# Products of ones on TensorE in the waits of an attention kernel, and the mean's weights behind the first values

## The edit

Warm_up now reads ones as a 128 x 128 tile, repeated four times along the columns; it can write to the bank of the keys or of the values, and first waits until what was last put into that bank has been read. The first call stays at eight products. Six follow the first spread_stats (there were three there, and one more behind mean_weights). One is new ahead of the first queries, and mean_weights stands behind the first values, with four products behind it. Six more products are put between the last steps of TensorE. On VectorE mean_factors, which waits for mean_weights, moves from behind group_stats(1) to behind query_max(0).

```diff
--- before.py
+++ after.py
@@ -72,7 +72,7 @@
         brow = sb("brow", [P, 2 * HIDDEN])
         brest = sb("brest", [P, 2 * HIDDEN])
         bpiece = sb("bpiece", [P, 2 * HIDDEN])
-        ones = sb("ones", [P, 512], BF16)
+        ones = sb("ones", [P, P], BF16)
         eps = sb("eps", [P, 1])
         half = sb("half", [P, 1])
         minus_half = sb("minus_half", [P, 2])
@@ -492,10 +492,17 @@
                     pe.wait_ge(semaphore, value)
                 held[bank].clear()
 
-            def warm_up(count):
+
+            issued = {"k": 0, "v": 0, "q": 0}
+            last_read = {"k": (k_ps, ksub_ready), "v": (v_ps, vs_ready), "q": (q_ps, qexp_ready)}
+
+            def warm_up(count, which="v"):
+                bank, read = last_read[which]
+                wait(pe, read, issued[which])
                 for n in range(count):
-                    nc.tensor.matmul(v_ps[:, 0, :], ones[:, 0:P], ones[:], start=True,
-                                     stop=True, skip_group_check=True)
+                    nc.tensor.matmul(bank[:, 0, :].rearrange("p (r n) -> p r n", n=P), ones[:],
+                                     ones[:].unsqueeze(1).broadcast_to([P, 4, P]), start=True, stop=True,
+                                     skip_group_check=True)
 
             def spread_stats(g):
                 pe.wait_ge(xmv_ready, g + 1)
@@ -560,7 +567,7 @@
                 for image in range(2):
                     ins = nc.tensor.matmul(
                         banks_[:, image, 0:CHUNKS * HIDDEN].rearrange("p (c n) -> p c n", c=CHUNKS),
-                        ones[rows(image), 0:P],
+                        ones[rows(image), :],
                         bias[rows(image), :].unsqueeze(1).broadcast_to([CHANNELS, CHUNKS, HIDDEN]),
                         start=False, stop=True, skip_group_check=True)
@@ -572,12 +579,14 @@
                 project(k_ps, p, 0)
                 wait(pe, b_ready, 1 if p == 0 else 0)
                 add_bias(k_ps, 0).then_inc(k_done, 1)
+                issued["k"] += 1
 
             def values(p):
                 wait_xn(pe, p)
                 wait(pe, vs_ready, p)
                 project(v_ps, p, 1)
                 add_bias(v_ps, 1).then_inc(v_done, 1)
+                issued["v"] += 1
 
             def queries(p):
                 wait_xn(pe, p)
@@ -587,6 +596,7 @@
                     ins = nc.tensor.matmul(q_ps[:, image, 0:PIX], w_q[rows(image), :], xn[rows(image), p, :],
                                            start=True, stop=True, skip_group_check=True)
                 ins.then_inc(q_done, 1)
+                issued["q"] += 1
 
             def context(p):
                 pe.wait_ge(vs_ready, p + 1)
@@ -635,15 +645,16 @@
                                   else (ve_ready, ROOTS[:p + 1].count("P")))
 
             pe.wait_ge(ones_ready, 1)
-            warm_up(8)
+            warm_up(8, "v")
             spread_stats(0)
-            warm_up(3)
-            mean_weights()
-            warm_up(1)
+            warm_up(6, "v")
             keys(0)
             spread_stats(1)
+            warm_up(1, "v")
             queries(0)
             values(0)
+            mean_weights()
+            warm_up(4, "k")
             keys(1)
             spread_norm(2)
             context(0)
@@ -697,11 +708,15 @@
             values(7)
             folds(6)
             variance(5)
+            warm_up(2, "k")
             outputs(6)
             context(7)
+            warm_up(1, "k")
             folds(7)
             variance(6)
+            warm_up(1, "k")
             outputs(7)
+            warm_up(2, "k")
             variance(7)
 
         @block.vector
@@ -865,12 +880,12 @@
             shift_coefficient(0)
             affine(0)
             group_stats(1)
-            mean_factors()
             group_moments(1)
             key_max(0)
             power_inputs(1)
             key_shift(0)
             query_max(0)
+            mean_factors()
             scale_coefficient(1)
             shift_coefficient(1)
             key_sums(0)
```

## What the kernel has to compute

```python
x = x + layer(group_norm(x, 32 groups))          # the outer norm has no weights

def layer(x, ...):
    res = x
    xn = group_norm(x, gn1_w, gn1_b, 32)
    qkv = einsum('oc,bchw->bohw', qkv_w, xn) + qkv_b      # 3 x 128 rows from 64 channels
    q, k, v = split(qkv)                                  # 8 heads of 16
    q_norm = softmax(q * scale, over pixels)
    k_norm = softmax(k, over the 16 channels of a head)
    context = einsum('bhdn,bhen->bhde', k_norm, v)
    out = einsum('bhde,bhdn->bhen', context, q_norm)
    out = einsum('oc,bchw->bohw', out_w, out) + out_b
    return group_norm(out, gn2_w, gn2_b, 1) + res
```

## The kernel as it stood

| | us |
|---|---|
| median of 3 runs (lowest, highest) | 53.12 (53.08, 53.16) |
| the profiled execution's own time | 53.62 |
| its span | 51.8 |
| TensorE busy | 41.4 |
| VectorE busy | 39.8 |
| ScalarE busy | 34.4 |
| GpSimd busy | 26.5 |

### One profiled run, no edit

How to read it: one execution, slowest core, us unless ns; L and a number is a source line. 1 busy time by engine, 2 the same in 40 slices (tenths; PEclk the granted TensorE clock), 3 DMA queues, 4 the chain that set the end, 5 groups by cost and what they waited for, 6 DMA issues and landing times.

```text
span 51.8 us, 1465 instructions
## 1 busy us (share of the span) xinstructions
PE 41.4 (80%) x496; PEld 28.8 (56%) x496; DVE 39.8 (77%) x118; ACT 34.4 (66%) x114; POOL 26.5 (51%) x62
## 2 busy tenths in 40 slices
PE   0899966914999999998999999989999595766200
PEld 0332544904698688865768858848867484550200
DVE  3007679999770999899999989999998799369430
ACT  4502209559959199479998869799898475963800
POOL 4000420384068000888487899686085899994000
PEclk9999999998555559999999999999999999995555
DMA  0497889920000000000000000000000013201752
GB/s 0 104 279 245 221 297 345 371 96 2 0 0 0 0 0 13 6 0 0 6 0 13 0 0 0 0 0 19 0 0 0 0 40 109 66 0 50 259 197 101
DMA packets 3560, 3.68 MB, mean 71 GB/s; under 512 B 601, under 2 KB 3041, under 8 KB 3553
## 3 DMA queue, kind: packets, MB, share of 16 engines
q1 hardware_dynamic: 2832, 3.15, 18.2%
q10 hardware_dynamic: 720, 0.43, 3.1%
HBM read 2.54 MB, written 1.05 MB: 69 GB/s over the span
## 4 chain that ended last, share of the span: by engine, by line
PE 64%; DVE 17%; ACT 7%; issue 5%; POOL 2%; ACTq 0%; DVEq 0%; POOLq 0%
PE c_ps L599 10%; PE k_ps L553 8%; PE q_ps L587 8%; PE o_ps L620 8%; PE v_ps L553 7%; PE v_ps L497 7%; PE c_ps L611 6%; PE o_ps L513 4%; DVE kmx L796 2%; PE k_ps L561 2%; PE o_ps L630 2%; POOL norm L264 2%; ACT sq_junk L405 2%; ACT fold L397 1%; ACT xn L372 1%
## 5 line engine op out<-in xcount | busy, mean ns | idle before, releaser
L388 ACT ACTIVATE eq<-q_ps,qshift 128x256 f32<-128x256 f32 x16 | 7.4, 470 | 2.1 <-DVE qshift L810 2.1
L290 POOL TENSOR_TENSOR tree<-ek 128x256 f32<-128x256 f32 x6 | 4.3, 724 | 7.6 <-ACT ek L383 7.6
L553 PE MATMUL k_ps<-w_sb,xn 64*128 64x128 f32 x64 | 6.3, 325 | 2.2 <-ACT xn L372 1.8
L264 POOL TENSOR_TENSOR norm<-pow_in,minus_half 128x2 f32<-128x2 f32 x5 | 3.6, 721 | 8.3 <-DVE pow_in L726 8.1
L553 PEld LDWEIGHTS k_ps<-w_sb,xn 64*128 64x128 f32 x64 | 5.1, 216 | 3.1 <-ACT xn L372 2.1
L620 PE MATMUL o_ps<-eq,fold 128*64 128x256 f32 x32 | 5.5, 421 | 1.6 <-ACT fold L397 1.1
L805 DVE TENSOR_REDUCE nqmax<-q_ps 128x2 f32<-128x512 f32 x8 | 5.4, 680 | 1.4 <-PE q_ps L587 1.2
L599 PEld LDWEIGHTS c_ps<-ek,vs 128*64 128x64 f32 x128 | 5.0, 148 | 2.2 <-DVE vs L825 1.0
L587 PE MATMUL q_ps<-xn,w_sb 64*128 64x256 f32 x32 | 6.0, 448 | 0.0
L497 PE MATMUL v_ps<-ones 128*128 128x512 bf16 x12 | 4.9, 556 | 1.4 <-DVE ones L709 1.4
L599 PE MATMUL c_ps<-ek,vs 128*64 128x64 f32 x128 | 5.8, 238 | 0.2
(11 more groups left out here) (84 smaller groups left out, 85.4 us busy)
## 6 DMA issues: line engine op xcount, KB each, us to landing
out_dram<-res SPq DMA_DIRECT2D x8, 128.0 KB, 1.8
xg_sb<-x_dram SPq DMA_DIRECT2D x1, 512.0 KB, 6.1
x_sb<-x_dram SPq DMA_DIRECT2D x1, 512.0 KB, 6.9
xg_sb<-x_dram SPq DMA_DIRECT2D x2, 128.0 KB, 3.4
x_sb<-x_dram SPq DMA_DIRECT2D x2, 128.0 KB, 3.3
xg_sb<-x_dram SPq DMA_DIRECT2D x1, 256.0 KB, 4.2
x_sb<-x_dram SPq DMA_DIRECT2D x1, 256.0 KB, 4.4
w_sb<-weights_dram ACTq DMA_DIRECT2D x1, 192.0 KB, 3.2
```

What stands on the lines that cost most here:

```text
L388: ins = nc.scalar.activation(eq[:, p, image, :], q_ps[:, image, 0:PIX], ACT.Exp, bias=qshift[:, p, image:image + 1], accum_out=qs[:, p, im ...
L553: nc.tensor.matmul(banks_[:, image, chunk * HIDDEN:(chunk + 1) * HIDDEN], xn[rows(image), p, chunk * P:(chunk + 1) * P], w_kv[rows(image), ...
```

## Forecast, written ahead of the run

The prediction took TensorE at half clock as the bound from 12.6 to 19.3 us, with VectorE the limit after the change. It summed 53.1 - 1.2 + 0.3 - 0.4 = 51.8 us, range 50.9 to 53.1 us.

## Measured

The edit saved 2.8% of the run time.

The changed kernel took 51.75 us, the median of four executions (51.60, 51.68, 51.82 and 52.64 us), against 53.14 us for the kernel before in the same comparison (four executions, 53.08 to 53.42 us). The ratio is 0.972, with a 95% interval of 0.967 to 0.977. In a later comparison it was 0.981 (0.976 to 0.985): 51.64 against 52.64 us. The ratios leave out executions more than 1.5% above the fastest of their kernel, and the medians do not.

What follows compares the result with a forecast made beforehand.

Steps and rivals of the forecast that it cites:

- the main mechanism: Front: mean's weights and products of ones fill TensorE's 1.80 us hole, clock stays at 2.4 GHz, VectorE becomes the limit.
- TensorE at full clock saves two thirds of VectorE's idle 1.82 us, 1.2 us: Stretch from 12.6 to 19.3 us: at most 1.82 us saved, 1.2 us taken as dependences remain, passing to the end.
- The moved factors of the mean delay the second pair's scale coefficient by 0.3 us: VectorE, coefficient at 11.11 us: factors ahead of it wait for the weights, so it and keys(1) start 0.3 us later.
- Products of ones in the last waits keep the clock up: 0.4 us: End, clock falling at about 46.7 us: 0.35 us saved in the last outputs, about 0.05 us in the last variance.
- The sum starts from 53.1 us: Whole kernel: 53.1 us as the starting time, from which the savings are taken and to which the delay is added.
- The rival: Front and end: clock falls despite added products, only the later coefficient is left, 53.4 us; slower by over 0.2% had 0.10.

Runs made afterwards that it cites:

- the execution of 55.99 us: Changed kernel with mean_weights and mean_factors in their old places and more products of ones filling the waits; its profiled execution, 55.99 us, others 51.08 to 52.00 us.

## Afterwards

### Why the prediction was right

The main cause of the measured gain is that TensorE's clock no longer falls at the front. The trace of before has a stretch of 6.8 us, from 12.5 to 19.4 us, at half clock (1.2 GHz) with TensorE busy throughout; the trace of the changed kernel has none before 49 us. Taking out only the five products of ones around the first queries and values, with the moved weights left in place, brought the fall back at 13.0 us, for 10.2 us, and the kernel took 52.94 to 54.74 us. On the same chip, a kernel that kept these five and lacked only the six at the end took 51.38 to 51.68 us. In a comparison on another chip, nine of eleven executions of the kernel before had mean granted clocks of 0.88 to 0.94 and took 52.16 to 52.92 us, and the changed kernel's six had 0.99 to 1.00 and took 51.40 to 51.80 us. The change also starts the first products 0.40 us earlier (1.04 instead of 1.44 us), by its smaller tile of ones; that did not keep the clock up, as it fell in three other kernels with that tile. Of the changed kernel's ten executions one took 52.64 us at a recorded clock of 1.00, and no trace shows why.

The Trainium skill, "TensorE: Matmul & The Clock Gate", Part 1, says that the lower level is TensorE's default and that activity releases it; the first eight products of ones, 3.59 us in the trace of the changed kernel against 1.47 us for the next six, agree with that.

The prediction was 51.8 us and the measured time 51.75 us, and the main mechanism was right. The sum came out so well partly by chance, since its three terms were off in size or in cause, and so was its starting point.

- *TensorE at full clock saves two thirds of VectorE's idle 1.82 us, 1.2 us.* This was too small. VectorE's maximum for the third pair's queries starts at 19.35 us instead of 20.90 us, in spite of a second pair that starts 0.48 us later. So about 2.0 us (1.55 + 0.48) were won between these two starts. VectorE's idle time between them fell from 1.99 to 0.23 us, and its busy time from 7.80 to 7.53 us: nearly all of the idle time went, not two thirds. VectorE went from 4.88 to 6.50 us of work in the same 6.70 us. The first xn and this maximum before, and then the maximum after, where the first xn starts at 7.31 us:

```profile
7.37 0.41 DVE L791 TENSOR_SCALAR xn<-x_sb,coef 128x256 f32<-128x256 f32 x1
...
20.90 0.69 DVE L805 TENSOR_REDUCE nqmax<-q_ps 128x2 f32<-128x512 f32 x1
```

```profile
19.35 0.68 DVE L820 TENSOR_REDUCE nqmax<-q_ps 128x2 f32<-128x512 f32 x1
```

- *The moved factors of the mean delay the second pair's scale coefficient by 0.3 us.* It was 0.48 us by the clock of the traces, and 0.54 us counted from the first xn. The weights, expected from 10.4 to 11.2 us, ran from 10.53 to 11.35 us. The prediction does not name the one product of ones ahead of the first queries as a part of this delay, and it stands on the way to the weights. Without this product and the four behind the weights, the coefficient started 3.87 us behind the first xn; with them it started 4.28 us behind it, and before the change 3.74 us. As the four come after the weights, about 0.41 us of the delay is that one product's, and 0.13 us the move's.
- *Products of ones in the last waits keep the clock up: 0.4 us.* The last outputs did go from 1.00 to 0.65 us, and VectorE's last step started 2.26 us behind their start instead of 2.70 us, so 0.44 us were won at the end between the two traces. But the added products are not the cause: without all six, the kernel took 51.55 us, and its last outputs took 0.65 us as well. With the front kept at full clock, the clock did not fall ahead of them in that trace. Why it fell there in the trace of before is not shown.
- *The sum starts from 53.1 us.* Its savings were read from a profiled execution of 53.62 us. Between the traces 1.94 us were saved, between the medians 1.39 us. The terms taken too small made up for the starting point, which was 0.5 us below the execution that they came from.

The rival, that the clock would fall in spite of the added products because one-column weights and ones are too little work, did not happen with the whole change, in any trace. Half of its reason holds: one-column weights without ones did not hold the clock.

A second part of the change, which the prediction does not mention, may help to hold the clock: six products of ones behind the first statistics instead of three. In two traces with three products there, and 0.72 and 1.01 us of idle time behind them, the clock fell at 7.5 and 7.2 us; in four traces with six it did not fall there, with 0.47 to 1.39 us of idle time behind them. The trace of before has three products and no fall there either, so this is what the traces suggest and was not isolated.

It stays open how much the delay of 0.54 us costs in the end. With the weights in their old place and every wait filled by ones, five of seven executions took 51.08 to 51.52 us against 51.40 to 51.80 us, which speaks for about 0.3 us. On another chip single executions went lower at a high recorded clock: one of 50.77 us (1.00) with weights and factors in their old places, and one of 50.97 us (0.96) of the kernel before, where the changed kernel's fastest took 51.40 us and the kernel without the six products at the end, on that same chip, 51.38 us. These suggest that where the clock stays up anyway the change costs 0.4 to 0.6 us, which was not isolated.

### What to carry to other kernels

Look at the granted clock in the stretch behind a wait before counting the wait itself: here 1.8 us of idle time was followed by 6.8 us at half clock, and with cheap products in the wait that stretch did not come. Put the filler where nothing downstream waits for TensorE, and take out, one at a time, fillers that the clock does not need: one product ahead of the queries delayed the second pair by 0.41 us, and six at the end did nothing that could be measured. Where executions of one kernel spread over 3 us, read the change from the clocks and the chain of several of them, as one profiled execution may be half a microsecond off its median.

### What the runs showed of the hardware

The length of the stretches at half clock changed between executions of one kernel, and their place between kernels of nearly the same instructions. The kernel before ranged from 50.97 to 54.72 us over two chips, at mean recorded clocks of 0.88 to 0.99. With six products at the end and the smaller tile of ones added to the kernel before, 6.8 us at half clock in two parts, 7.5 to 10.9 us and 14.3 to 17.7 us, cost much less than in one part from 12.5 us on: the maximum for the third pair's queries started 12.31 us behind the first xn instead of 13.53 us, and 12.04 us behind it in the changed kernel.

The recorded clock can be wrong ahead of its first change. In the execution of 55.99 us it stood at 1.00 throughout, while seven products of ones took 2.89 us, about 0.41 us each, up to 17 us, where four took 1.02 us in the changed kernel. The durations of like instructions are the better witness. The Trainium skill, "TensorE: Matmul & The Clock Gate", Part 1, warns that clock events in a trace have been unreliable and should be checked against another measure; this trace agrees. Five executions of the kernel before of 54.55 to 54.72 us, with recorded clocks of 0.99, may be of this kind; no trace shows them.
